# A channel gate with softmax attention over tokens: the second pass runs both token halves in a row, then all transposes, then the channel side's matmuls, with transfers issued for two tiles at a time

### Which function is being tuned?

```python
def layer(x, Wq, bq, Mk, Mv, bv, gamma, beta):      # x is the group-normalised input
    q = jnp.einsum('bhwc,dc->bhwd', x, Wq) + bq
    attn = jnp.einsum('bnc,kc->bnk', q.reshape(b, h * w, c), Mk)
    attn = jax.nn.softmax(attn, axis=1)             # over the 4096 tokens of an image
    attn = attn / (1e-9 + attn.sum(axis=2, keepdims=True))
    out = jnp.einsum('bnk,ck->bnc', attn, Mv) + bv
    mean, var = out.mean(axis=(0, 1)), out.var(axis=(0, 1))
    out = (out - mean) * jax.lax.rsqrt(var + 1e-5) * gamma + beta
    out = out.reshape(b, h, w, c) + x
    return jnp.where(out > 0, out, 0.2 * out)

y = x + layer(_gn(x), Wq, bq, Mk, Mv, bv, gamma, beta)   # _gn: 32 groups of 16 channels
```

### Which lines change?

TensorE's loop now runs, for step i, the second half of the token side of tile i-1 and the first half of tile i in a row, then both `turn_back` calls, the transposes of the attention for tile i+2, and last `channel_side(i+1)`, which does the eight transposes of x ahead of its six matmuls and waits for the attention's low part only between the two. ScalarE's and VectorE's loops follow that order. SyncE's queue waits until two tiles are done, then issues two stores, two loads of x and two loads of attention.

```diff
--- before.py
+++ after.py
@@ -31,7 +31,7 @@
 X_SLOTS = 12
 A2_SLOTS = 8
 X2_AHEAD = 8
-GROUP = 1
+GROUP = 2
 
 CM = 2
 
@@ -316,10 +316,10 @@
 
             for g in range(0, NS, GROUP):
 
+                for h in range(2):
+                    sp.wait_ge(y_ready[h], g + GROUP)
                 for i in range(g, g + GROUP):
                     q = i % X_SLOTS
-                    for h in range(2):
-                        sp.wait_ge(y_ready[h], i + 1)
                     sp.dma_start(y_st[i], ring[:, q, :]).then_inc(y_stored[q], 16)
                 for n in range(g + X2_AHEAD, g + X2_AHEAD + GROUP):
                     if X_SLOTS <= n < NS:
@@ -617,25 +617,26 @@
                                           zs[:, i % 2, c, (2 * h + t) * P:(2 * h + t + 1) * P], ident[:, :])
                 mm.then_inc(turned_back, 1)
 
-            def channel_side(i, c):
+            def channel_side(i):
                 b = i // SB
-                if c == 0:
-                    pe.wait_ge(x2_loaded[i % X_SLOTS], loads(x2_loaded, i))
-                    pe.wait_ge(attnT_lo_ready, i + 1)
-                    if i % SB == 0:
-                        pe.wait_ge(Wc_lo_ready, b + 1)
-                if i >= 1:
-                    pe.wait_ge(z_ready, CM * (i - 1) + c + 1)
-                for t in range(4):
-                    xt = ring[:, i % X_SLOTS, t * C + c * P:t * C + (c + 1) * P]
-
-                    pe.matmul(q_b[:, c, t * P:(t + 1) * P], xt, ident[:, :], is_transpose=True,
-                              start=(t == 0), stop=False, skip_group_check=True)
-                W_hi, W_lo = (W[:, b % 2, c * P:(c + 1) * P] for W in (Wc_hi, Wc_lo))
-                pe.matmul(q_b[:, c, :], W_hi, attnT_hi[:, i % 3, :], start=False, stop=False, skip_group_check=True)
-                pe.matmul(q_b[:, c, :], W_hi, attnT_lo[:, i % 3, :], start=False, stop=False, skip_group_check=True)
-                pe.matmul(q_b[:, c, :], W_lo, attnT_hi[:, i % 3, :], start=False, stop=True, skip_group_check=True)\
-                  .then_inc(q_filled, 1)
+                pe.wait_ge(x2_loaded[i % X_SLOTS], loads(x2_loaded, i))
+                for c in range(CM):
+                    if i >= 1:
+                        pe.wait_ge(z_ready, CM * (i - 1) + c + 1)
+                    for t in range(4):
+                        xt = ring[:, i % X_SLOTS, t * C + c * P:t * C + (c + 1) * P]
+
+                        pe.matmul(q_b[:, c, t * P:(t + 1) * P], xt, ident[:, :], is_transpose=True,
+                                  start=(t == 0), stop=False, skip_group_check=True)
+                pe.wait_ge(attnT_lo_ready, i + 1)
+                if i % SB == 0:
+                    pe.wait_ge(Wc_lo_ready, b + 1)
+                for c in range(CM):
+                    W_hi, W_lo = (W[:, b % 2, c * P:(c + 1) * P] for W in (Wc_hi, Wc_lo))
+                    pe.matmul(q_b[:, c, :], W_hi, attnT_hi[:, i % 3, :], start=False, stop=False, skip_group_check=True)
+                    pe.matmul(q_b[:, c, :], W_hi, attnT_lo[:, i % 3, :], start=False, stop=False, skip_group_check=True)
+                    pe.matmul(q_b[:, c, :], W_lo, attnT_hi[:, i % 3, :], start=False, stop=True, skip_group_check=True)\
+                      .then_inc(q_filled, 1)
 
             token_weights()
             weights(0)
@@ -644,25 +645,22 @@
             rows(0)
             turn_attn(1)
             constants(0)
-            channel_side(0, 0)
+            channel_side(0)
             pe.wait_ge(neg_ones_ready, 1)
-            token_side(0, 0)
-            channel_side(0, 1)
-
-            for i in range(NS):
+
+
+            for i in range(NS + 1):
                 b = i // SB
                 if i >= 1:
                     token_side(i - 1, 1)
+                if i < NS:
+                    token_side(i, 0)
+                if i >= 1:
                     turn_back(i - 1, 1)
-                if i + 1 < NS:
-                    channel_side(i + 1, 0)
-                if i >= 1:
-                    token_side(i, 0)
-                turn_back(i, 0)
+                if i < NS:
+                    turn_back(i, 0)
                 if i + 2 < NS:
                     turn_attn(i + 2)
-                if i + 1 < NS:
-                    channel_side(i + 1, 1)
                 if b + 1 < B:
                     if i % SB == 2:
                         weights(b + 1)
@@ -670,8 +668,8 @@
                         rows(b + 1)
                     if i % SB == 4:
                         constants(b + 1)
-            token_side(NS - 1, 1)
-            turn_back(NS - 1, 1)
+                if i + 1 < NS:
+                    channel_side(i + 1)
 
         @block.scalar
         def _(act):
@@ -786,14 +784,14 @@
             act.activation(neg_ones[:, :], row_mask[:, :].to_broadcast([P, P]), ACT.Identity, scale=-1.0).then_inc(neg_ones_ready, 1)
             evict(0, 0)
             evict(0, 1)
-            evict(1, 0)
-            for i in range(NS):
+            for i in range(NS + 1):
                 b = i // SB
-                leaky(i, 0)
+                if i >= 1:
+                    leaky(i - 1, 1)
+                if i < NS:
+                    leaky(i, 0)
                 if i + 2 < NS:
                     copy_attnT(i + 2)
-                if i + 1 < NS:
-                    evict(i + 1, 1)
                 if b + 1 < B:
                     if i % SB == 2:
                         copy_weights(b + 1)
@@ -801,9 +799,9 @@
                         copy_rows(b + 1)
                     if i % SB == 4:
                         copy_constants(b + 1)
-                leaky(i, 1)
-                if i + 2 < NS:
-                    evict(i + 2, 0)
+                if i + 1 < NS:
+                    evict(i + 1, 0)
+                    evict(i + 1, 1)
 
         @block.vector
         def _(dve):
@@ -1049,12 +1047,16 @@
             split_attn(0)
             split_attn(1)
             split_constants(0)
-            for i in range(NS):
+            for i in range(NS + 1):
                 b = i // SB
-                add_x(i, 0)
+                if i >= 1:
+                    add_x(i - 1, 1)
+                if i < NS:
+                    add_x(i, 0)
                 if i >= 1:
                     finish(i - 1, 1)
-                finish(i, 0)
+                if i < NS:
+                    finish(i, 0)
                 if i + 2 < NS:
                     split_attn(i + 2)
                 if b + 1 < B:
@@ -1065,8 +1067,6 @@
                         split_weights(b + 1)
                     if i % SB == 4:
                         split_constants(b + 1)
-                add_x(i, 1)
-            finish(NS - 1, 1)
 
 
 # ---- launch: one core; inputs and outputs as the reference has them ----
```

### What does the profiler show before the change?

One profiled execution on the slowest core, in us unless ns is written; L12 is line 12 of the kernel. 1 busy time (PEld: TensorE's weight loads), 2 busy tenths in 40 slices (PEclk: granted clock), 3 DMA queues, 4 the chain that ended last, 5 costly groups with the idle time before them and its releaser, 6 DMA issues.

```text
span 1632.5 us, 27913 instructions
## 1 busy us (share of the span) xinstructions
PE 1578.8 (97%) x10008; PEld 1266.5 (78%) x10008; DVE 1227.3 (75%) x2321; ACT 943.6 (58%) x1580; POOL 902.9 (55%) x705
## 2 busy tenths in 40 slices
PE   6999999999999999999879999999999999999997
PEld 6677777777777777776558888888888888888886
DVE  6688888888888888886646767777777767776776
ACT  5666666666666666665425555555555555555554
POOL 0267777777777777778833344334433444344332
PEclk9999999999999999999859999999999999999999
DMA  9666666666666666665626999999999999999994
GB/s 349 209 211 218 225 209 211 226 212 217 216 220 209 216 224 214 212 221 200 231 84 212 390 388 389 391 390 389 394 391 391 396 388 389 399 385 391 392 393 204
DMA packets 94057, 473.42 MB, mean 290 GB/s; under 512 B 10321, under 2 KB 11361, under 8 KB 44769
## 3 DMA queue, kind: packets, MB, share of 16 engines
q1 hardware_dynamic: 93920, 471.65, 78.2%
HBM read 303.83 MB, written 167.77 MB: 289 GB/s over the span
## 4 chain that ended last, share of the span: by engine, by line
PE 93%; issue 2%; DVE 2%; POOL 1%; DMA 1%; ACT 1%; SPq 0%; POOLq 0%; DVEq 0%; ACTq 0%
PE ps L499 20%; PE ps L468 13%; PE ps L632 8%; PE ps L616 7%; PE ps L506 5%; PE ps L604 5%; PE ps L605 4%; PE ps L607 4%; PE ps L606 4%; PE ps L637 4%; PE ps L635 4%; PE ps L636 4%; PE ps L592 3%; PE ps L531 3%; PE ps L524 3%
## 5 line engine op out<-in xcount | busy, mean ns | idle before, releaser
L418 POOL TENSOR_TENSOR stage<-ring,r_bc 128x1024 f32<-128x1024 f32 x128 | 305.4, 2386 | 459.4 <-DVE ps L1035 453.6
L915 DVE BATCH_NORM_STATS2 bnst<-ring 128x6 f32<-128x512 f32 x512 | 316.0, 679 | 56.5 <-ACT ring L698 56.4
L499 PE MATMUL ps<-ring,ATs 128*128 128x512 f32 x768 | 354.0, 597 | 0.6 <-ACT soft L685 0.5
L1035 DVE TENSOR_TENSOR ps<-ps,stage 128x512 f32<-128x512 f32 x256 | 177.8, 695 | 224.3 <-PE ps L607 224.3
L774 ACT ACTIVATE ps<-ps 128x512 f32<-128x512 f32 x256 | 149.0, 582 | 315.6 <-DVE ps L1035 315.6
L1041 DVE TENSOR_TENSOR ring<-ps,ring 128x1024 f32<-128x1024 f32 x256 | 300.4, 1215 | 3.6 <-ACT ps L774 3.6
L698 ACT ACTIVATE ring<-ps 128x1024 f32<-128x1024 f32 x256 | 248.1, 1021 | 54.6 <-PE ps L468 54.2
L468 PE MATMUL ps<-ident,stage 128*128 128x128 f32 x2048 | 246.5, 274 | 10.8 <-DMA stage<-in_x_dram 9.5
L468 PEld LDWEIGHTS ps<-ident,stage 128*128 128x128 f32 x2048 | 228.3, 141 | 12.9 <-issue 5.7
L499 PEld LDWEIGHTS ps<-ring,ATs 128*128 128x128 f32 x768 | 136.0, 190 | 124.0 <-issue 122.4
L768 ACT ACTIVATE stage<-ps,Tcol,rstd 128x512 f32<-128x512 f32 x256 | 199.6, 780 | 37.8 <-PE ps L637 23.2
(11 more groups left out here) (147 smaller groups left out, 2692.0 us busy)
## 6 DMA issues: line engine op xcount, KB each, us to landing
stage<-in_x_dram SPq DMA_DIRECT2D x128, 1024.0 KB, 5.1
ring<-in_x_dram SPq DMA_DIRECT2D x128, 1024.0 KB, 9.8
out_dram<-ring SPq DMA_DIRECT2D x128, 1024.0 KB, 7.4
attn_spill<-attn SPq DMA_DIRECT2D x128, 256.0 KB, 2.2
attn<-attn_spill SPq DMA_DIRECT2D x128, 256.0 KB, 9.9
ring<-in_L_conv_Wq_dram SPq DMA_DIRECT2D x1, 1024.0 KB, 8.4
ring<-in_L_conv_Mk_dram SPq DMA_DIRECT2D x1, 256.0 KB, 5.2
ring<-in_L_conv_Mv_dram SPq DMA_DIRECT2D x1, 256.0 KB, 4.3
```

The source lines that it names most:

```text
L418: pool.tensor_tensor(xr[:, i % 2, :, :], xt, r_bc[:, b % 2, :].unsqueeze(1).to_broadcast([P, 4, CC]), ALU.mult).then_inc(xr_ready, 1)
L499: pe.matmul(bank, ATs[:, par, c, :], ring[:, n % X_SLOTS, c * ST:(c + 1) * ST], start=(c == 0), stop=False, skip_group_check=True)
L915: ins = dve.bn_stats(bnst[:, s // SB % 2, c, s % SB, :], ring[:, s % X_SLOTS, c * ST:(c + 1) * ST])
```

### How long did it take before?

| | |
|---|---|
| time, median of 3 | 1635.63 us |
| the profiled execution's own time | 1634.49 us |
| its span | 1632.5 us |
| busy: TensorE matmul / weight load | 97% / 78% |
| busy: VectorE / ScalarE / GpSimd | 75% / 58% / 55% |
| second pass, 1200 to 1400 us: TensorE matmul | 196.78 of 200 us |
| same stretch: VectorE / ScalarE / GpSimd | 142.18 / 109.19 / 81.67 us |
| same stretch: DMA share, rate | 1.01, 392 GB/s |
| granted TensorE clock in that stretch | 1.00 of full speed |

### Faster or slower?

The kernel now needs 2.3% less time.

| kernel | time, median | ratio to before (95% interval) |
|---|---|---|
| before | 1635.47 us (6 runs) | |
| with the change | 1596.74 us (6 runs, 1595.58 to 1602.33) | 0.9772 [0.9755, 0.9789] |

The change makes the kernel 38.7 us faster. The profiled execution has a span of 1593.7 us.

The account below looks back on a forecast made before the run. TensorE's sequence set the pace; without its two waits it alone would take 1568 us, 68 us less. Nearly full DMA engines were to leave a gain of 20 to 40 us, pairs costing 2.7 us: 1604 us, range 1572 to 1630.

Parts of the forecast that it names:

- the cause of the gain: Second pass: the new order removes two TensorE waits, 43.9 us over 83 tiles, 0.53 us a tile.
- TensorE alone: Second pass paced only by TensorE's sequence: about 5.49 us a tile, 68 us less over 128 tiles, 1568 us.
- what the transfers take back: Second pass: transfers already fill the DMA engines, so only 20 to 40 us of the 68 us are gained.
- TensorE's two stalls: Second pass, over 83 tiles: waits of 22.5 us before the transposes of x and 21.4 us before the token side.
- between a token half and its successor in the same bank: TensorE's loop: transposes and channel matmuls, some 3.6 us, leave time for add, activation and finish (0.7 + 0.6 + 1.2 us).
- the first stall's end: Before the transposes of x: the 22.5 us go, as transposes no longer wait for the low part, by then a step old.
- The step that failed: Second pass: DMA share 1.01 at 392 GB/s read as full; 287 MB take 733 us, or 718 at 400 GB/s.
- The way to the other side: Steady stretch: paired bursts lower the DMA rate by 3%, loads set the pace, about 1645 us; slower by over 0.2%: chance 0.10.
- a cost of 2.7 us, at the end: End of the kernel: issuing in pairs makes the store of the last tile but one wait for the last, about 2.7 us.
- the ring: Tile buffer: leaves tens of us against landing of 7.5 to 9.9 us; transfers can lag some 20 us before TensorE waits.

### Why was the prediction right, and where it was not?

**The outcome.** Forecast were 1604 us in a range of 1572 to 1630, faster; measured were 1596.74. Direction, range and the cause of the gain were right. The account of what takes part of it back was wrong in its main step, and that the sum came out near is luck: TensorE alone was put at 1568 us and measured 1578.4, 10 us more, and what the transfers take back was put at 36 us and measured 18.3, 18 us less.

**The main cause.** The new order of calls takes TensorE's two stalls away. With the order alone, and transfers issued for one tile at a time, the kernel took 1578.4 us, 57.2 less than the 1635.57 beside it. With the paired transfers alone it took 1637.51 us. The whole gain is the order's, and the pairs give back 18.3 us of it; no run here shows a gain from them.

**Both stalls were real and separate.** The prediction read 22.5 us ahead of the transposes of x and 21.4 us ahead of the token side in 500 us, 0.27 and 0.26 us a tile, and added them up. With only the wait for the attention's low part moved behind the first transposes, in the old order, the kernel took 1602.55 us: 33.0 us, 0.26 a tile, are gone, and the wait for VectorE's finish stays, 21.8 us in 500. The new order brings the other 24.2 us (1602.55 to 1578.4).

**Why they go.** VectorE works one list in order: the add of a token half, two finishes, then the split that makes the attention's low part. In the old order (start, us, what):

```profile
1200.40 0.70 DVE L1035 TENSOR_TENSOR ps<-ps,stage 128x512 f32<-128x512 f32 x1 [1.86 <-PE ps L607]
1201.01 2.35 DVE L1041 TENSOR_TENSOR ring<-ps,ring 128x1024 f32<-128x1024 f32 x2
1202.28 0.19 PEld L604 LDWEIGHTS ps<-Wt_hi,attnT_hi 128*128 128x128 f32 x1 [0.41 <-DVE ring L1041]
1203.27 0.68 DVE L1028 TENSOR_TENSOR attnT_lo<-ps,attnT_hi 128x512 fp32r<-128x512 f32 x1
1204.02 0.42 PEld L632 LDWEIGHTS ps<-ident,ring 128*128 128x128 f32 x4 [0.34 <-issue]
```

The next token half (line 604) needs the first of the two finishes, which ends at about 1202.2, and TensorE has waited 0.41 us for it. The transposes of x (line 632) start 0.07 us after the split has ended, at 1203.95. The profile names no engine for this wait ("issue"); that it was the wait for the low part is shown by moving it. With the order alone:

```profile
1202.39 2.35 DVE L1039 TENSOR_TENSOR ring<-ps,ring 128x1024 f32<-128x1024 f32 x2
1204.85 0.19 PEld L604 LDWEIGHTS ps<-Wt_hi,attnT_hi 128*128 128x128 f32 x1
```

The first finish ends at about 1203.6, and TensorE comes for it at 1204.85. The prediction said that 3.6 us now lie "between a token half and its successor in the same bank". That distance was a whole step in the old order too. What grew, to about the size that the prediction gave, is the stretch from the end of a token half, whose add stands ahead of the awaited finish, to the next token half: 1.8 us without the stall in the old order, too little for the add (0.7) and the finish (1.2), and 3.4 now.

**One reason given was not needed.** The prediction put the first stall's end down to both the new place of the wait and the low part being a step old. In the new order with the wait back ahead of all transposes the time was 1578.37 us, the same. Being early is enough (with the order alone, a split ended at 1205.33 us and the transposes that need it started at 1208.16); the place of the wait matters only in the old order.

**The floor was mis-sized by 10 us.** The prediction expected TensorE alone at 1568 us (0.53 us a tile gained); with the order alone it was 1578.4, and with half of each store left out 1579.06, where no transfer is waited for. The starts of the stores show why. In the old order:

```profile
1262.72 0.34 SPq L323 DMA_DIRECT2D out_dram<-ring  x1
1268.75 0.34 SPq L323 DMA_DIRECT2D out_dram<-ring  x1
1274.92 0.34 SPq L323 DMA_DIRECT2D out_dram<-ring  x1
1280.95 0.34 SPq L323 DMA_DIRECT2D out_dram<-ring  x1
```

In the new order, one tile at a time:

```profile
1270.32 0.34 SPq L323 DMA_DIRECT2D out_dram<-ring  x1
1276.00 0.34 SPq L323 DMA_DIRECT2D out_dram<-ring  x1
1281.88 0.34 SPq L323 DMA_DIRECT2D out_dram<-ring  x1
1288.02 0.34 SPq L323 DMA_DIRECT2D out_dram<-ring  x1
1293.45 0.34 SPq L323 DMA_DIRECT2D out_dram<-ring  x1
```

A plain step fell from 6.03 to 5.44 us, more than predicted. But three steps in eight also prepare the next image's weights (steps of 5.68, 5.88 and 6.14 us). In the old order this work cost 0.15 us in eight steps (one step of 6.17). There it ran where TensorE stood anyway: the two transposes of the weights started at 1207.93, and the token half behind them at 1208.30 without a wait, 6.02 us after the one before. Now it costs 1.38 us in eight (0.24 + 0.44 + 0.70), 0.15 us more a tile. A gain of 0.59 less 0.15 is 0.44 us a tile, 56 us in all.

**The step that failed: the DMA engines taken for full.** The prediction read the DMA share of 1.01 at 392 GB/s as the transfers' limit, allowed 400 at most, and from 287 MB concluded that the pass could shrink by 20 to 40 us. (Its own sum, 733 or 718 us of the 773, gives 40 or 55; no row stands for expecting less.) With the order alone they moved 421 GB/s from 1000 to 1500 us with no wait of TensorE for a transfer, at a share of 1.02, and the gain was 57 us. The share was 1.01 at 392 GB/s, at 403 and at 409 too: in this kernel it does not tell how much more could be moved. The bytes for a tile divided by TensorE's pace (2.36 MB in 6.02 us) gave 392, not the engines. The way to the other side, that pairs lower the rate by 3% and give 1645 us, did not come: with the paired transfers alone the rate was 392 GB/s, as before, and with pairs in the new order 420 and 421. (The 1645 us was not worked out: 3% of the 733 us would be 22 us, not 9.)

The Trainium skill, "Perfetto Trace Analysis", section "Identifying the Most-Contended Engine", says to judge DMA by throughput and not by occupancy, which misleads with 16 engines; these traces agree, with 392 and 421 GB/s at shares of 1.01 and 1.02. The Trainium skill's "Perfetto Trace Analysis", section "Engine Utilization", under "Roofline", puts the ceiling of a core that runs alone at about 435 GB/s; the highest rate of a full 100 us here is 421, below it.

**What did take time back: lead, not rate.** The prediction gave the pairs a cost of 2.7 us, at the end, and said that the ring leaves tens of us before TensorE waits for a transfer. The end cost is as predicted: from the end of the last finish to the end of the span it takes 4.6 us with single transfers and 7.5 with pairs, 2.9 more. The rest, 16 us, it did not see. It looked at the loads of x, and the shortest lead was that of the attention. Its eight slots are used two tiles ahead of the rest of the work. With pairs, the load for tile g+8 goes out when tile g+1 is finished, in step g+2, and is used in step g+6: four steps, less about 1.4 us by which the finish ends behind the transposes of the attention in its step, less the 3.1 us that the queue needs to issue two stores and two loads of x ahead of it. Read from the trace (1100 to 1300 us), a load so issued is used 17.1 to 19.0 us later. With single transfers there are five steps and less ahead of it, 24.6 to 26.3 us. The landing time of these loads was 12.9 us between 900 and 1000 us, 17.6 between 1200 and 1300 and 18.4 in the next 100, where the waits began: 16.1 us in all, and by as much, 16.0 us, the last finish starts later than with the order alone (1585.00 against 1569.05 us). With the attention loads issued ahead of the rest of each pair they landed in 10.9 us and were used 20.4 to 21.7 us after their issue; the waits were gone at the same bytes and the same pairs, 1580.49 us. So of the 18.3 us that the pairs cost, about 16 are the attention loads' lead, and 2 to 3 the end.

**What stays open.** With single transfers landing also rose to 20.0 us (order alone, attention loads, 1450 to 1540 us) at a steady 421 GB/s; why it creeps up was not tried. With the change the rate fell from 420 to 384 GB/s as TensorE began to wait. The fall follows the waits and is not their cause, since with the attention loads issued first 421 GB/s held to 1500 us. Fewer requests follow from the waits, but why the busy share stays at 0.99 and the loads still take 20 us to land while less is moved was not tried.

### What carries over to other kernels?

Find each stall of the bounding engine by its own row and test it alone: here two, of 0.27 and 0.26 us a tile, added up, and the work that had been hidden in them came out when they were gone. Don't read the capacity of the DMA engines from a busy share of 1: a stretch that asked for more got more. Before transfers are batched, compute for every stream, the small ones too, the lead from issue to use less what is issued ahead of it in the batch, and set it against the landing time that the faster kernel will have. Here the small load with few slots was the one that was late first, and issuing it first gave back 16.3 of 18.3 us. Single transfers were still the fastest of these runs, by 2.1 us.

### What did the runs show of the hardware?

The DMA share of this core's 16 engines was 1.01 to 1.02 at rates of 392, 409 and 421 GB/s, and 0.90 at 326 GB/s. At 421 GB/s landing times crept up, for a 1 MB load of x from 10.3 us (900 to 1000 us) to 19.8 us (1450 to 1540 us) with single transfers; at 409 GB/s (only the wait moved, old order) they were 9.6 and 10.5 us in the same stretches. That fits a demand close to what can be moved at 421; where the limit lies no run shows. Pairs left the rate as it was: 392 GB/s in the old order, and 421 in the new one with the attention loads first.
